# Image chunks ahead of text chunks in the token stage of a fused tokenizer, attention and LSTM kernel

**Trace summary.** One profiled execution on the slowest core, in us unless ns is written; L12 is line 12 of the kernel. 1 busy time (PEld: TensorE's weight loads), 2 busy tenths in 40 slices (PEclk: granted clock), 3 DMA queues, 4 the chain that ended last, 5 costly groups with the idle time before them and its releaser, 6 DMA issues. The chain is left out here.

```text
span 698.6 us, 24803 instructions; the slowest of 8 cores (693.4 to 698.6 us)
## 1 busy us (share of the span) xinstructions
PE 618.6 (89%) x10364; PEld 564.1 (81%) x10364; DVE 497.0 (71%) x1587; ACT 358.3 (51%) x1197; POOL 268.7 (38%) x428
## 2 busy tenths in 40 slices
PE   0869999998789949999999999999999999997643
PEld 0758888887677739999999999999999999997213
DVE  3767888887447966676767676777777777777395
ACT  4466887884527963444444444444444444444233
POOL 2476878876815522222222222222222222222270
PEclk9998999999799969999999999999999999999786
DMA  8501111100000000000000000000000000000005
GB/s 184 164 17 31 32 31 32 31 16 2 1 1 0 2 1 2 4 3 3 4 4 3 3 3 3 4 3 3 3 3 3 4 4 3 3 3 2 3 0 136
DMA packets 12114, 13.18 MB, mean 19 GB/s; under 512 B 1624, under 2 KB 11230, under 8 KB 11744
## 3 DMA queue, kind: packets, MB, share of 16 engines
q1 hardware_dynamic: 12000, 11.56, 6.2%
HBM read 9.20 MB, written 2.36 MB: 17 GB/s over the span
## 5 line engine op out<-in xcount | busy, mean ns | idle before, releaser
L1039 PE MATMUL g<-hop,whh 128*128 128x72 f16 x5712 | 206.8, 198 | 1.8 <-DVE hop L1113 1.4
L1012 PE MATMUL g<-xr_words,wih 128*128 128x144 f16 x2880 | 204.9, 228 | 3.2 <-PEq L75 3.2
L1039 PEld LDWEIGHTS g<-hop,whh 128*128 128x128 f16 x5712 | 191.7, 100 | 14.2 <-DVE hop L1113 1.9
L1012 PEld LDWEIGHTS g<-xr_words,wih 128*128 128x128 f16 x2880 | 186.0, 99 | 3.6 <-issue 3.6
L964 ACT ACTIVATE gi<-g 128x144 f32<-128x144 f32 x240 | 70.3, 293 | 144.9 <-PE g L1039 143.8
L1108 DVE TENSOR_TENSOR_SCAN cpair<-fo,cpair 128x144 f32<-128x144 f32 x240 | 109.9, 458 | 10.6 <-ACT fo L967 2.3
L1103 DVE SCALAR_TENSOR_TENSOR cpair<-gi 128x72 f32<-128x72 f32 x240 | 53.3, 222 | 85.9 <-ACT gi L964 85.9
L894 POOL TENSOR_TENSOR hid<-fo,tc 128x72 f32<-128x72 f32 x128 | 49.7, 389 | 153.8 <-ACT tc L972 153.8
L972 ACT ACTIVATE tc<-cpair 128x72 f32<-128x72 f32 x240 | 64.3, 268 | 69.3 <-DVE cpair L1108 69.3
L894 POOL TENSOR_TENSOR warm_h<-fo,tc 128x72 f32<-128x72 f32 x112 | 42.8, 382 | 134.1 <-ACT tc L972 134.1
L1113 DVE SCALAR_TENSOR_TENSOR hop<-fo,tc 128x72 f16<-128x72 f32 x240 | 64.7, 270 | 13.1
(11 more groups left out here) (157 smaller groups left out, 760.5 us busy)
## 6 DMA issues: line engine op xcount, KB each, us to landing
xc<-x SPq DMA_DIRECT2D x16, 256.0 KB, 2.7
out<-done_rows SPq DMA_DIRECT2D x9, 256.0 KB, 4.0
xr_words<-w_hh SPq DMA_DIRECT2D x1, 1024.0 KB
xr_words<-w_ih SPq DMA_DIRECT2D x1, 1024.0 KB
wun_both<-w_spline SPq DMA_DIRECT2D x1, 768.0 KB
rows<-txt SPq DMA_DIRECT2D x2, 256.0 KB, 3.7
ekT_both<-w_ih SPq DMA_DIRECT2D x1, 512.0 KB
squares<-w_qkv SPq DMA_DIRECT2D x1, 384.0 KB, 6.1
```

The costliest lines, as they stand in the source:

```text
L1012: mm = pe.matmul(out, wih[:, wp, kc, m, :], xr[:, xp, kc, l0:l0 + GROUP, k0:k0 + S], start=(g == 0 and kc == 0 and (wp, xp) == PARTS[0]), ...
L1039: return pe.matmul(gates(s, half, m // 2)[:, m % 2, k, :], whh[:, part[0], kc, half * 4 + m, :], hop[:, par, part[1], kc, :], start=False, ...
```

**Timings so far.**

| | us |
|---|---|
| time, median of 3 runs | 700.32 (699.77 to 700.49) |
| the profiled execution's own time | 700.53 |
| its span on the slowest core | 698.6 |
| TensorE busy | 618.6 (89%) |
| VectorE busy | 497.0 (71%) |
| ScalarE busy | 358.3 (51%) |
| GpSimd busy | 268.7 (38%) |

**Reference program.**

```python
# per batch element b; x: (4, 256, 64, 64), txt: (4, 512, 256), h: (4, 4608, 256)
x_flat = x.reshape(b, c, h * w).transpose(0, 2, 1)
h = silu(x_flat) @ W_base.T + b_base + sigmoid(x_flat[..., None] * bases).flatten() @ W_spline.T + b_spline
h = concatenate([h, txt], axis=1)                       # tokens
u = layernorm(h); xn = u / max(norm(u), 1e-12) * g_pre * 16
q, k, v = split(xn @ w_qkv)                             # 4 heads of 32
k, v = concat(mem_k, k), concat(mem_v, v)
q = softmax(q, over the head's features) * 32 ** -0.5
k = softmax(k, over the tokens)
y = ((k @ v.T) applied to q) @ w_out + b_out
h = h + rmsnorm(y, g_out) + u                           # attention with its residual
s = lstm(layernorm(h), W_ih, W_hh, b_ih + b_hh)         # 4,608 steps
g = argmax(s @ W_lin.T + b_lin); w = g * s; inc = cumsum(w)
h = h + 2 * s + (inc - w) * fw_att + (inc[-1] - inc) * bw_att
```

**Patch.** The chunks are taken in the order image 0 to 2, text 0, image 3 to 6, text 1, image 7 to 15. The loads are issued in the order of use, and the spline weights come in three loads with a semaphore each. VectorE alone prepares spline, base and QKV weights (the fp16 copies were ScalarE's), the spline weights one base after the other. GpSimd subtracts the last feature from one half of w_ih in each of two steps, with the sum of the gate biases in the first of them, and takes two split steps where the next chunk is text or there is none. The load of w_hh has its own semaphore. Left out of the diff below are the declarations of the semaphores.

```diff
--- before.py
+++ after.py
@@ -63,7 +63,11 @@
     CI, CT = x.shape[1] // CH, txt.shape[0] // CH
     C = CI + CT
 
-    ORDER = [*range(CI, C), *range(CI)]
+    ORDER = list(range(CI))
+    for n, at in enumerate((3, 8)):
+        ORDER.insert(at, CI + n)
+    IMAGE = [c if c < CI else None for c in ORDER] + [None, None]
+    assert sorted(ORDER) == list(range(C)) and IMAGE[:2] == [0, 1]
 
     WIDE = 4
     WC = WIDE * P
...
...
@@ -273,31 +285,36 @@
                 reach(sp, spline_ready, (k - 1) * NB)
                 sp.dma_start(xc[k % 2][:], x[:, chunk(k)].rearrange("(h p) n -> p h n", p=P)).then_inc(x_in[k % 2], 16)
 
+            sp.dma_start(hbase[:], bases).then_inc(hbase_in, 16)
+            load_x(0)
+            for j in SPLINES:
+                sp.dma_start(wsp32[:, j], w_spline[:, j]).then_inc(wsp_in[j], 16)
+            sp.dma_start(wba[:], w_base).then_inc(wba_in, 16)
+            load_x(1)
+            for dst, src in ((gpre[:], g_pre), (wqkv32, w_qkv)):
+                sp.dma_start(dst, src).then_inc(wqkv_in, 16)
+            for dst, src in ((bias_rows[0:1, 0, :], b_spline), (bias_rows[0:1, 1, :], b_base)):
+                sp.dma_start(dst, src).then_inc(bias_rows_in, 16)
+            load_x(2)
             for c in range(CI, C):
                 sp.dma_start(rows[:, tiles(c), :], txt[chunk(c - CI), :].rearrange("(t p) d -> p t d", p=P))\
                     .then_inc(txt_in, 16)
-            for dst, src in ((hbase[:], bases), (gpre[:], g_pre), (wqkv32, w_qkv)):
-                sp.dma_start(dst, src).then_inc(hbase_in, 16)
-            load_x(0)
-            for dst, src in ((wsp32, w_spline), (wba[:], w_base), (bias_rows[0:1, 0, :], b_spline),
-                             (bias_rows[0:1, 1, :], b_base)):
-                sp.dma_start(dst, src).then_inc(wsp_in, 16)
-            load_x(1)
+            sp.dma_start(staged[:, 1], w_ih).then_inc(lstm_in, 16)
+
+            sp.dma_start(wlast, w_ih[P - 1:P, HALVES - 1].rearrange("o m c -> o (m c)").broadcast_to([P, 8 * P]))\
+                .then_inc(lstm_in, 16)
+            sp.dma_start(hh_bias[:], b_hh).then_inc(lstm_in, 16)
+
+            sp.wait_ge(wqkv_ready, 1)
+            sp.dma_start(gate_bias, b_ih).then_inc(lstm_in, 16)
+            load_x(3)
+            sp.dma_start(staged[:, 0], w_hh).then_inc(whh_in, 16)
             for dst, src in ((wo, w_out), (mk, mem_k), (mv, mem_v), (bo, b_out.broadcast_to([P, E])),
                              (go, g_out.broadcast_to([P, E]))):
                 sp.dma_start(dst[:], src).then_inc(weights_in, 16)
-            sp.dma_start(staged[:, 0], w_hh).then_inc(lstm_in, 16)
-            sp.dma_start(staged[:, 1], w_ih).then_inc(lstm_in, 16)
-
-            sp.dma_start(wlast, w_ih[P - 1:P, HALVES - 1].rearrange("o m c -> o (m c)").broadcast_to([P, 8 * P]))\
-                .then_inc(lstm_in, 16)
-            sp.dma_start(hh_bias[:], b_hh).then_inc(lstm_in, 16)
-
-            sp.wait_ge(prep, 2)
-            sp.dma_start(gate_bias, b_ih).then_inc(lstm_in, 16)
-            for k in range(2, CI):
+            for k in range(4, CI):
                 load_x(k)
-                if k == 4:
+                if k == 7:
 
                     sp.wait_ge(bias_sum, 1)
                     sp.wait_ge(last_out, HALVES)
@@ -324,13 +341,13 @@
                 pool.wait_ge(consts, 11 + h)
                 pool.memset(head_mask[h * DH:(h + 1) * DH, h * DH:(h + 1) * DH], float(DH) ** -0.5)\
                     .then_inc(consts, 1)
-            def last_feature_out():
-
-                pool.wait_ge(lstm_in, 5 * 16)
-                for k in range(HALVES):
-                    w = staged[:, 1, k].rearrange("p m c -> p (m c)")
-                    pool.tensor_tensor(w, w, wlast, ALU.subtract).then_inc(last_out, 1)
-                pool.tensor_tensor(gate_bias, gate_bias, hh_bias[:], ALU.add).then_inc(bias_sum, 1)
+            def last_feature_out(k):
+
+                pool.wait_ge(lstm_in, 4 * 16)
+                w = staged[:, 1, k].rearrange("p m c -> p (m c)")
+                pool.tensor_tensor(w, w, wlast, ALU.subtract).then_inc(last_out, 1)
+                if k == 0:
+                    pool.tensor_tensor(gate_bias, gate_bias, hh_bias[:], ALU.add).then_inc(bias_sum, 1)
 
             STEPS = 6
             SPLIT = 2 * HALVES * STEPS
@@ -341,6 +358,8 @@
                 dst, src = (whh, wih)[w], staged[:, w, k]
                 half = slice(4 * (1 - step % 2), 4 * (2 - step % 2))
 
+                if n == 0:
+                    pool.wait_ge(whh_in, 16)
                 if n == HALVES * STEPS:
                     pool.wait_ge(bias_in, 16)
                 reach(pool, parts, n)
@@ -363,9 +382,12 @@
                         pool.tensor_tensor(spl_parts[k % 2][:, 1, j], spl[:, j], spl_parts[k % 2][:, 0, j], ALU.subtract)\
                             .then_inc(low_pool, 1)
 
+            pool.wait_ge(consts, 11 + HEADS)
+            splines_low(0)
+            split = 0
             for i in range(C):
-                if CT <= i + 1 < C:
-                    splines_low(i + 1 - CT)
+                if IMAGE[i + 1] is not None:
+                    splines_low(IMAGE[i + 1])
                 pool.wait_ge(roots_in, i + 1)
 
                 pool.tensor_tensor(proot[:], vroot[:], expo[:], ALU.pow).then_inc(roots, 1)
@@ -375,11 +397,13 @@
                     row = rows[:, ORDER[i] * TPC + t, :]
                     pool.tensor_scalar(row, row, sone[i % 2][:, t:t + 1], smean[i % 2][:, t:t + 1], ALU.mult, ALU.add)\
                         .then_inc(s_ready, 1)
-                if i == CT:
-                    last_feature_out()
-                if CT + 2 <= i < CT + 2 + SPLIT:
-                    split_step(i - CT - 2)
-            for n in range(C - CT - 2, SPLIT):
+                if 2 <= i < 2 + HALVES:
+                    last_feature_out(i - 2)
+                elif i >= 2 + HALVES:
+                    for _ in range(1 if IMAGE[i + 1] is not None else 2):
+                        split_step(split)
+                        split += 1
+            for n in range(split, SPLIT):
                 split_step(n)
 
 
@@ -412,9 +436,6 @@
 
         @block.scalar
         def _(act):
-            act.wait_ge(w_scaled, HALVES)
-            act.activation(wqkv[:, 0], wqkv32, ACT.Copy).then_inc(w_high, 1)
-
             def rows_high(c):
 
                 act.wait_ge(uT_psum, c + 1)
@@ -438,11 +459,9 @@
                     if n == 0 and c >= 0:
                         rows_high(c)
 
-            act.wait_ge(prep, 1)
+            act.wait_ge(hbase_ready, 1)
             splines(0, -1)
-            rows_high(0)
-            act.wait_ge(w_scaled, HALVES + 1)
-            act.activation(wsp[:, 0], wsp32, ACT.Copy).then_inc(w_high, 1)
+            splines(1, -1)
             def keys(c):
                 act.wait_ge(k_psum, c + 1)
                 act.activation(kT_all[:, chunk(ORDER[c])], p_k[:, 0:CH], ACT.Copy, scale=1.0 / W_SCALE).then_inc(k_kept, 1)
@@ -455,7 +474,7 @@
                 act.wait_ge(qT_psum, c + 1)
                 act.activation(qT_all[:, chunk(ORDER[c])], p_qT[:, 0:CH], ACT.Copy).then_inc(qT_ready, 1)
 
-            for i in range(2, C + 2):
+            for i in range(1, C + 2):
                 if i - 2 == C - 1:
                     keys(C - 1)
 
@@ -474,8 +493,8 @@
                                    scale=1.0 / W_SCALE).then_inc(v_kept, 1)
                     act.wait_ge(qs_ready, c + 1)
                     act.activation(qt[c % 2][:], qt[c % 2][:], ACT.Exp, scale=1.0 / W_SCALE).then_inc(q_exp, 1)
-                if 1 <= i + 1 - CT < CI:
-                    splines(i + 1 - CT, i - 1)
+                if i + 1 < C and IMAGE[i + 1] is not None:
+                    splines(IMAGE[i + 1], i - 1)
                 elif i - 1 < C:
                     rows_high(i - 1)
 
@@ -529,7 +548,11 @@
                 products += [(j, h, wp, sp) for wp, sp in PARTS for j in SPLINES[1:] for h in range(HALVES)]
                 for j, h, wp, sp in products:
                     if t == 0 and (j, h, wp, sp) == (SPLINES[0], 0, *PARTS[0]):
+                        if k == 0:
+                            pe.wait_ge(wsp_ready, 1)
                         pe.wait_ge(spl_low, k + 1)
+                    if t == 0 and k == 0 and (j, h, wp, sp) == (SPLINES[1], 0, *PARTS[0]):
+                        pe.wait_ge(wsp_ready, NB)
                     if t == 0 and h == 0 and j != SPLINES[0]:
                         if (wp, sp) == PARTS[0]:
                             pe.wait_ge(spline_ready, k * NB + SPLINES.index(j) + 1)
@@ -547,12 +570,12 @@
                 mm.then_inc(qT_psum, 1)
 
             for i in range(C + 1):
-                k = i - CT
-                if 0 <= k < CI:
+                k = IMAGE[i]
+                if k is not None:
 
                     reach(pe, h_taken, k - 1)
                     if k == 0:
-                        pe.wait_ge(prep, 3)
+                        pe.wait_ge(wba_ready, 1)
```

(133 more changed lines are left out.)

**Predicted.** TensorE was taken to set the pace in the token stage, at 8.73 us an image. The terms 9 + 5 - 16 gave 2 us against the change, shaded to 1 us: 701.0 us, range 696.0 to 705.5.

**Effect.** The edit cost 0.95% of the run time.

| | before, us | after, us |
|---|---|---|
| time, median | 700.4 | 706.8 (706.29 to 707.6, 4 runs) |
| span of the slowest core | 698.6 | 704.7 |
| first image's token sums taken | 33.18 | 23.85 |
| last image's token sums taken | 171.40 | 177.01 |

The ratio is 1.0095, 95% interval 1.0076 to 1.0115: 6.4 us slower. In some executions the cores of one die ran at a lower granted clock and took longer, as in one of the four of the kernel before (713.5 us, without which its median is 700.3); all other figures here are from executions and cores without that.

What follows compares the result with a forecast made beforehand.

Steps and rivals of the forecast that it cites:

- The start, 9 us won: Start of the token stage: x and spline weights loaded first bring the first image's sums from 33.18 to about 24 us.
- Text in mid-stream, some 8 us each, 16 in all: Text steps among images: 4 us TensorE idle, about 2.8 us work, 0 to 2.5 us slow clock each.
- Bias work, 7 us lost before, perhaps 5 back: GpSimd's two subtractions and bias sum held up splines and roots by 7 us; spread over two steps, perhaps 5 return.
- the way to 705 us: Strongest slower case: bias work delays third image's low parts and text's roots, clock falls in both text steps; slower 0.38.
- Shading by 1 us for a start that may come sooner: The summed loss of 2 us was reduced to 1 us because the start may come out sooner.
- Behind the last image nothing changes: Stages behind the token stage are unchanged, so the time moves by as much as the last image's token sums.
- 9 + 5 - 16: Token stage sum: 9 us from the start, 5 from spread bias work, 16 lost to texts; 2 us against the change.

**Why the prediction missed.**

The prediction was 701.0 us, no clear change, range 696.0 to 705.5; the kernel took 706.8 us, slower by 6.4. **The main cause is that the two text chunks, taken out of the start, cost 9 us each in the stream of images, 18 us, and only 9.3 us came back at the start.** Intervals between the times at which VectorE takes the token sums of two images are 8.7 us as a rule and 17.7 us with a text between; 4.2 us more stand in the interval of the first text, through GpSimd's subtractions and bias sum (the bias work), which cost some 8 us in the kernel before. Point by point:

- *The start, 9 us won.* It held, size and mechanism: first token matmul at 12.71 us (forecast 12), first sums at 23.85 us (forecast 24) where they were taken at 33.18. How much of it the loads and weights gave and how much the texts' leaving, no run separates.
- *Text in mid-stream, some 8 us each, 16 in all: the first step that failed, by its size.* Measured 9.0 us for text 1. TensorE's idle time was 4.4 us (2.65 and 1.72) where the sum had 4, and the lower clock came in full: three groups of matmuls took 1.11, 1.46 and 2.56 us instead of 0.66, 0.82 and 1.50, 2.1 us in rows, where the sum had about 1.2. The mechanism was also only half named: a wait that nothing fills suggests that filling helps. With the gaps filled by spare matmuls the clock stayed up at the second text and its step still took 8.2 us more than usual; with images' token matmuls put into the wait the two texts cost nearly what they did (within 0.8 us each, 705.1 and 705.4 us in all); with both texts behind all images they took 9.0 and 9.2 us each (707.3 us). The price is the chain over TensorE, ScalarE and VectorE in program order, 9.0 us where an image step takes 8.7, although a text chunk has only some 2.8 us of TensorE work (an estimate). That filling and overlap shorten it by less than 1 us is shown; which link of the chain could be shortened is not.
- *Bias work, 7 us lost before, perhaps 5 back: the second term mis-sized.* The two intervals from image 0 to image 2 fell by 8.1 us, and 4.2 us of that came back at text 0; with the work cut to one column the text interval was 18.0 instead of 22.2 us. Net 4 us. The prediction named this delay, but only as the way to 705 us, and did not see the part in which VectorE is held: the scaling of the output bias took 2.43 us beside the second subtraction, 0.28 us alone. Moved away from it, the scaling gave back 0.6 to 1.0 us over two intervals, as on five cores the lower clock then held up the token matmuls (3.77 instead of 2.13 us on one of them). In the kernel before, spreading this work alone gave 697.0 us against 700.2, so this part of the change gains by itself.
- *Shading by 1 us for a start that may come sooner.* It had no row behind it, and the start came out as forecast. Its 1 us against the change would also be 701.3 us, not 701.0.
- *Behind the last image nothing changes.* Nearly: from the last image's sums to the normalised context of the attention, cores took 26.3, 27.4 or 28.2 us before and 27.4 to 28.3 us after, median 27.4 and 28.1, with the same instructions. That is 0.7 us more, a term that the sum had at nothing.

With the measured terms the sum is 9.3 + 4 - 18 - 0.7, about 5.4 us against the change, beside 6.4 measured. Most of the rest is rounding: counted from the very intervals of before in which no text stood (8.35 and 8.45 us, not the mean of 8.7), the texts cost 9.6 and 9.4 us, and the sum is about 6.3. The forecast's 9 + 5 - 16 erred by 2 and by 1 in the same direction, and the range ended 1.3 us short.

That VectorE is held by GpSimd fits the Trainium skill, "SBUF — State Buffer", section "SBUF: two separate sides": the two share a pair of ports as an exclusive lock for a whole instruction, and a VectorE operation in a two-port mode, or one with two SBUF inputs against a GpSimd one that reads SBUF, is blocked when the GpSimd one started first. The trace agrees: with the bias work spread in the kernel before, a 128x4 add with two SBUF inputs took 1.80 us instead of 0.16 and ended at 45.79 us, GpSimd's bias sum beside it at 45.76.

**What to carry to other kernels.**

TensorE busy for 19.6 of 20 us, as in the image stream of the kernel before (120 to 140 us), does not say that a chunk with less matmul work is cheap: in a software pipeline over several engines, ask how long the chain from one chunk to the next is without that work, since it may be just as long. Short chunks belong where another limit already makes everybody wait; here that was the start, where the spline weights were ready at 21.50 us, the first text's matmuls had ended by 22.15 us and the first token matmul began at 22.25 us. The new loads with the texts left in front were not run, so what that pair would give is open. Before work is spread over steps, look at which instruction of the partner engine stands beside each piece.

**What was unexpected of the hardware.**

- The lower clock of TensorE (granted 0.51 over 5 us) made the keys' matmuls 1.8 times as long (1.46 instead of 0.82 us), but with the gaps filled and the clock up the step gave back only 0.8 us of 9. Where token matmuls stood in the chain it cost more: with the scalings moved away, the interval of the first text was 20.2 us on cores that kept the clock and 21.9 us on those that did not.
- In one and the same execution the stage behind the last image took 26.3 us on some cores and 28.2 us on others, by how long the lower clock was granted there. The same window of a core of the kernel before with the long tail (core 0) and of one with the short (core 2), columns: stretch, its us, then busy us of PE, PEld, DVE, ACT and POOL with the number of instructions, granted clock, DMA share, GB/s:

```profile
187.00:191.00 4.00, 4.00 (x25) 4.00 (x24) 1.08 (x3) 2.74 (x8) 3.78 (x4) 0.62 0.00 0
```
```profile
187.00:191.00 4.00, 4.00 (x39) 4.00 (x37) 2.07 (x3) 2.00 (x6) 3.78 (x4) 1.00 0.00 0
```
